# Attention and the FFN stage in one block: the first FFN steps placed among attention's last operations, and denominators of four tiles transposed and inverted together

## The edit

The barrier between attention and the last stage is gone: each engine goes from its last attention instruction to its first step of the last stage, with semaphores for the buffers. The last stage's buffers lie over attention's (slots of the ring of exponentials, the score rows, the projections' v buffer). The loads of block 0 are issued before the second to last attention store, those of block 1 between the last two. TensorE does step 0 of the last stage before the last values matmuls, and steps 1 and 2 ahead of the last 64 denominator matmuls, which now write bank 3; step 3 waits for the copy of that bank. VectorE does step 0 ahead of the last two sums of exponentials, and steps 1 and 2 between the last copy of outputs and the last copy of denominators. ScalarE makes one square root on a constant behind its last exponential. The denominators of four tiles (16 rows each) are loaded into one 128x128 tile by four transfers, transposed once in four steps, and inverted by one 64 columns wide reciprocal once in four steps, where before each step had a transpose and a 16 columns wide reciprocal. The work per tile is otherwise the same.

```diff
+    def den_bank(st):
+
+        return 3 if st == ITEMS * QB - 1 else out_bank(st % QB)
+
...
+        def last_stores():
+
             for h in range(2):
-                sp.wait_ge(a_store[h], (LAST * QB // 2) * 32 + 32)
-            attn_first, den_first, first_in = first
-            sp.dma_start(attn_first[:], dram["attn"][0, :, 0:BLK].rearrange("(c p) t -> p c t", p=P)).then_inc(first_in, 16)
-            sp.wait_ge(a_const, 5)
-            sp.dma_start(den_first[0:H, :], dram["den"][0:H, 0:BLK]).then_inc(first_in, 16)
+                sp.wait_ge(a_store[h], (LAST * QB // 2) * 32 + 32 + 32)
+            last_stage.load_first(sp)
+            store(LAST, QB - 2)
+            last_stage.load_second(sp)
+            store(LAST, QB - 1)
...
-            for qb in range(QB):
+            for qb in range(QB - 2):
                 store(LAST, qb)
-            finish_stores()
+            last_stores()
         for h in range(2):
             sp.wait_ge(a_store[h], ITEMS * QB // 2 * 32 + 32)
+        last_stage.load_rest(sp)
...
+        last_stage.wait_for_buffers(pool)
+        last_stage.rest(pool, last_stage.pool_step, 0)
...
-                    last = nc.tensor.matmul(banks[rows, out_bank(qb), cols], ones[:], part[:, h, cols],
+                    last = nc.tensor.matmul(banks[rows, 3 if split else out_bank(qb), cols], ones[:], part[:, h, cols],
...
+                    if it is LAST and qb == QB - 1 and kt == KT - 1 and half == 0:
+                        pe.wait_ge(a_prob, ITEMS * ITEM_UNITS - 2 + SLOTS)
+                        pe.wait_ge(a_dout, ITEMS * QB - 1 + 2)
+                        last_stage.pe_step(0, 0)
...
                 steps(scores, it + 1, phase + 1, 0, range(HEAD))
             else:
+                pe.wait_ge(a_out, ITEMS * QB)
+                last_stage.pe_step(0, 1)
+                last_stage.pe_step(0, 2)
                 for piece in range(len(DEN_TILES)):
                     denominators(it, QB - 1, piece)
+                pe.wait_ge(a_dout, ITEMS * QB + 2)
...
+        last_stage.rest(pe, last_stage.pe_step, 3)
...
+        last_stage.act_table(act)
+        last_stage.wait_for_buffers(act)
+        last_stage.rest(act, last_stage.act_step, 0)
+        last_stage.wait_for_outputs(act)
...
-            nc.vector.tensor_copy(den_sb[:, parity, :], banks[:, out_bank(parity), :]).then_inc(a_dout, 1)
+            nc.vector.tensor_copy(den_sb[:, parity, :], banks[:, den_bank(st), :]).then_inc(a_dout, 1)
...
                         continue
+                    if st == ITEMS * QB - 1 and kt == KT - 1:
+                        last_stage.wait_for_buffers(dve)
+                        last_stage.dve_step(0, 0)
...
         copy_out(ITEMS * QB - 1, 1)
+        last_stage.dve_step(0, 1)
+        last_stage.dve_step(0, 2)
         copy_den(ITEMS * QB - 1, 1)
...
+        last_stage.rest(dve, last_stage.dve_step, 3)
...
-    ident3 = sb("ident3", [P, P], FP32)
+    LAST_BLOCK = ITEMS * QB - 1
+    FREE_TILES = KT - 2
+
+    def slot(i):
+        return shared.probs[:, i]
...
-    x_in = sb("x_res", [P, 2, TPB, D], FP32)
-    attnT = [first[0], sb("attnT1", [P, DC, BLK], FP32)]
-    den_in = [first[1], sb("den_in1", [P, BLK], FP32)]
-    rden = sb("rden", [P, 2, H], FP32)
...
+    root = sb("root", [P, 1], FP32)
+    x_in = [early.v_out[:], slot(0)]
+    attnT = [sb("attnT0", [P, DC, BLK], FP32)[:], slot(1)]
+    den_in = [sb(f"den_in{k}", [P, P], FP32) for k in range(2)]
+    rden = sb("rden", [P, 2, TPB * H], FP32)
+    attn, res1 = slot(2)[:, 0:2], slot(2)[:, 2:4]
+    clipped, res2 = slot(3)[:, 0:2], slot(3)[:, 2:4]
+    y2 = slot(4)
+    yT_hi, yT_lo = early.yT_hi, early.yT_lo
+    y = rows32[:, Y_SLOTS:2 * Y_SLOTS]
...
     def aT_bank(s):
-        return banks[:, s % 2, :]
+        return banks[:, 4 + s % 2, :]
 
     def den_bank(s):
-        return banks[:, 6 + s % 2, 0:H]
+        return banks[:, 6 + s // TPB, 0:TPB * H]
 
     def yT_bank(s):
         return banks[:, 2 + s % 2, :]
 
     def ffn_bank(s):
-        return banks[:, 4 + s % 2, :]
+        return banks[:, s % 2, :]
...
+    def wait_for_buffers(engine):
+
+        engine.wait_ge(shared.a_pv, LAST_BLOCK * KT + FREE_TILES + P_RING)
+        for pair in range(2):
+            engine.wait_ge(shared.a_sum[pair], LAST_BLOCK * KT + FREE_TILES + P_RING)
...
+    def load_rows(sp, b, batch, column, k):
+        src = dram["attn"][bass.ds(batch, 1), :, bass.ds(column, BLK)]
+        sp.dma_start(attnT[k], src.rearrange("o (c p) t -> p (o c) t", p=P)).then_inc(f_in[k], 16)
+        for t in range(TPB):
+            src = dram["den"].rearrange("(n h) t -> n h t", n=N)[bass.ds(batch, 1), :, bass.ds(column + t * P, P)]
+            sp.dma_start(den_in[k][t * H:t * H + H, :], src.rearrange("o h t -> (o h) t")).then_inc(f_in[k], 16)
+        load_x(sp, b, k)
+
+    def load_first(sp):
+        sp.wait_ge(f_const, 3)
+        load_rows(sp, 0, 0, 0, 0)
+
+    def load_second(sp):
+        wait_for_buffers(sp)
+        load_rows(sp, 1, 0, BLK, 1)
...
+    def load_rest(sp):
         with sp.Fori(0, ROUNDS - 1) as r:
...
+            blocks = [sp.snap(r * 2 + 2 + i) for i in range(2)]
+            batches = [sp.snap((r * 2 + 2 + i) // QB) for i in range(2)]
+            columns = [sp.snap((r * 2 + 2 + i) % QB * BLK) for i in range(2)]
...
+                sp.wait_ge(f_res[0], blocks[i] * TPB + TPB)
+                load_rows(sp, blocks[i], batches[i], columns[i], i)
...
+    def pe_step(r, j):
+        t, s = tile(r, j, ATTN)
+        if t is not None:
+            k = s // TPB
+            cols = slice(s % TPB * P, (s % TPB + 1) * P)
+            if s % TPB == 0:
+                pe.wait_ge(f_in[k], r * 16 * (1 + TPB) + 16 * (1 + TPB))
+            pe.wait_ge(f_attn, t + 1)
+            if s % TPB == 0:
+                nc.tensor.transpose(banks[:, 6 + k, 0:P], den_in[k][:], ident3[:])
+            for c in range(DC):
+                last = nc.tensor.transpose(aT_bank(s)[:, c * P:(c + 1) * P], attnT[k][:, c, cols], ident3[:])
+            last.then_inc(f_aT, 1)
...
+    def act_table(act):
+        act.wait_ge(f_const, 1)
+        nc.scalar.activation(root[:], eps[:], ACT.Sqrt)
...
+            statistics(t, s, which, (res1, res2)[which], (2 * TPB, Y_SLOTS)[which])
+        attn_t, attn_s = tile(r, j, ATTN)
+        if attn_t is not None:
+            dve.wait_ge(f_aT, attn_t + 1)
+            dve.wait_ge(f_attn, attn_t + 1)
+            if attn_s % TPB == 0:
+                nc.vector.reciprocal(rden[:, attn_s // TPB], den_bank(attn_s)).then_inc(f_rden, 1)
+        for t, s, which in norms:
+            aggregate(t, s, which)
+        if attn_t is not None:
+
+            k, place = divmod(attn_s, TPB)
+            dve.wait_ge(f_rden, r * (PERIOD // TPB) + k + 1)
+            dve.wait_ge(f_res[0], attn_t + 1 - 2 + 2 * TPB)
+            nc.vector.tensor_tensor(attn[:, attn_s % 2].rearrange("p (h d) -> p h d", h=H),
+                                    aT_bank(attn_s).rearrange("p (h d) -> p h d", h=H),
+                                    rden[:, k, place * H:place * H + H].unsqueeze(2).to_broadcast([P, H, HD]), ALU.mult).then_inc(f_attn, 1)
...
-        first = (whole.enter_context(nc.sbuf_tensor("attnT0", [P, DC, BLK], FP32)),
-                 whole.enter_context(nc.sbuf_tensor("den_in0", [P, BLK], FP32)), whole.enter_context(nc.semaphore("f_in0")))
-        with ExitStack() as ctx:
-            attend(nc, ctx, dram, banks, ffn, first, early)
-        with ExitStack() as ctx:
-            normalise_and_ffn(nc, ctx, dram, x_blocks, ffn, first, banks, out_tiles)
+        shared = Shared(nc, whole)
+        last_stage = normalise_and_ffn(nc, whole, dram, x_blocks, ffn, shared, early, banks, out_tiles)
+        attend(nc, whole, dram, banks, ffn, shared, early, last_stage)
 
```

More of the change, by code:

```diff
@@ L15 @@
 from concourse import mybir
+from collections import namedtuple
 from contextlib import ExitStack
@@ L404, in _, with attend @@
                                     ALU.mult, ALU.add).then_inc(early.s_qrow, 1)
-def attend(nc, ctx, dram, banks, ffn, first, early):
+def attend(nc, ctx, dram, banks, ffn, shared, early, last_stage):
     wf_scaled = ffn[4]
@@ L594, in _ @@
         pool.wait_ge(a_const, 1)
-        nc.gpsimd.memset(first[1][:], 0.0).then_inc(a_const, 4)
+        last_stage.pool_constants(pool)
         pool.sem_inc(m_max, 2)
@@ L764, in _ @@
         act.sem_inc(a_dout, 2)
+        last_stage.act_credits(act)
         def item(it):
@@ L843, in _, with normalise_and_ffn @@
         copy_out(ITEMS * QB - 1, 1)
+        last_stage.dve_step(0, 1)
+        last_stage.dve_step(0, 2)
         copy_den(ITEMS * QB - 1, 1)
-def normalise_and_ffn(nc, ctx, dram, x, ffn, first, banks, out):
+        last_stage.rest(dve, last_stage.dve_step, 3)
+Stage = namedtuple("Stage", "load_first load_second load_rest pool_constants wait_for_buffers rest pool_step pe_credits pe_step "
```

(209 more changed lines are left out.)

77 lines of the change are left out of this document (7 added, 70 removed).

## The computation

```python
q, k, v = (x @ Wq.T, x @ Wk.T, x @ Wv.T)          # split into 16 heads
energy = jnp.einsum('nhqd,nhkd->nhqk', q, k)
attn = jax.nn.softmax(energy / jnp.sqrt(jnp.float32(hd)), axis=3)
out = jnp.einsum('nhql,nhld->nhqd', attn, v)
x = _layernorm(x + out)
w = (weights >= 0.0).astype(x.dtype) * 2.0 - 1.0
y = jnp.clip(jnp.einsum('bsi,oi->bso', x, w) * scale + bias, -100.0, 100.0)
x = _layernorm(x + y)
```

## Where the time went without the edit

| | |
|---|---|
| median of 3 runs | 2722.1 us (2721.2 to 2722.92) |
| time of the profiled execution | 2722.26 us |
| its span in the trace | 2720.1 us |
| TensorE busy | 2686.5 us (99%) |
| VectorE busy | 2332.4 us (86%) |
| ScalarE busy | 2260.7 us (83%) |
| GpSimd busy | 505.0 us (19%) |
| chain that ended last, TensorE's share | 78% |

### Profiler output for the unedited kernel

The page is one execution under the profiler, slowest core; times in us unless marked ns, Lnnn a source line. Parts: engine busy times, 40 slices in busy tenths (PEclk is TensorE's granted clock), DMA queues, the critical chain, the costliest instruction groups (busy, mean ns, idle before and its releaser), DMA issues.

```text
span 2720.1 us, 92190 instructions
## 1 busy us (share of the span) xinstructions
PE 2686.5 (99%) x38720; PEld 1566.2 (58%) x38720; DVE 2332.4 (86%) x2751; ACT 2260.7 (83%) x2726; POOL 505.0 (19%) x533
## 2 busy tenths in 40 slices
PE   9999999999999999999999999999999999989998
PEld 8888888744444444444444444444444444447887
DVE  7444444389999999999999999999999999979998
ACT  5333333399999999999999999999999999975665
POOL 1000000011111111111111111111111111115665
PEclk9999999999999999999999999999999999999999
DMA  6555555568686777868677686777868677655553
GB/s 231 191 194 192 186 186 186 197 145 167 132 173 137 167 154 153 171 126 175 137 161 166 139 172 133 168 153 154 172 127 175 137 165 159 141 137 187 190 188 136
DMA packets 244281, 446.23 MB, mean 164 GB/s; under 512 B 18626, under 2 KB 133314, under 8 KB 241732
## 3 DMA queue, kind: packets, MB, share of 16 engines
q0 software_dynamic: 55008, 200.30, 39.4%
q1 hardware_dynamic: 179108, 222.61, 25.6%
q10 hardware_dynamic: 9792, 17.83, 1.7%
HBM read 122.43 MB, written 117.96 MB: 88 GB/s over the span
## 4 chain that ended last, share of the span: by engine, by line
PE 78%; issue 1%; DVE 0%; ACT 0%; DMA 0%; POOL 0%; SPq 0%; ACTq 0%; POOLq 0%; DVEq 0%
PE banks L637 34%; PE banks L669 33%; PE banks L1021 6%; PE banks L690 2%; PE banks L1010 1%; PE banks L1003 1%; PE banks L1017 1%; PE banks L1004 0%; ACT y L1039 0%; DVE partial L835 0%; DMA den_in<-scratch_den 0%; DVE stats L1084 0%; DVE clipped L1108 0%; ACT L1035 0%; POOL res L985 0%
## 5 line engine op out<-in xcount | busy, mean ns | idle before, releaser
L780 ACT ACTIVATE probs<-banks 128x1024 f32<-128x1024 f32 x2048 | 1877.7, 1815 | 4.8 <-PE banks L637 4.8
L637 PE MATMUL banks<-score_rows 97*32 97x512 f16 x16384 | 1257.7, 382 | 3.9 <-POOL den_in L595 3.9
L669 PE MATMUL banks<-probs,v_keys 128*32 128x256 f32 x16384 | 1248.8, 379 | 0.5 <-ACT probs L780 0.5
L835 DVE TENSOR_TENSOR partial<-partial,probs 128x1024 f32<-128x1024 f32 x896 | 1038.7, 1220 | 0.0
L669 PEld LDWEIGHTS banks<-probs,v_keys 128*32 128x32 f32 x16384 | 504.9, 110 | 411.5 <-ACT probs L780 0.9
L637 PEld LDWEIGHTS banks<-score_rows 97*32 97x32 f16 x16384 | 342.7, 95 | 520.0 <-ACT probs L780 430.8
L609 POOL DMA_DIRECT2D total<-partial x382 | 328.8, 862 | 1546.6 <-DVE partial L835 1490.2
L831 DVE TENSOR_TENSOR partial<-probs 128x1024 f32<-128x1024 f32 x384 | 453.4, 1221 | 11.3 <-ACT probs L780 2.6
L356 DVE TENSOR_TENSOR qk_lo<-banks,qk_hi 128x512 f16<-128x512 f32 x128 | 88.4, 690 | 241.5 <-ACT qk_hi L311 241.5
L311 ACT ACTIVATE qk_hi<-banks 128x512 f16<-128x512 f32 x128 | 76.0, 595 | 185.1 <-PE banks L228 185.1
L228 PE MATMUL banks<-xT_hi,w_hi 128*128 128x512 f32 x512 | 197.5, 390 | 0.0
(11 more groups left out here) (95 smaller groups left out, 2078.6 us busy)
## 6 DMA issues: line engine op xcount, KB each, us to landing
total<-partial POOLq DMA_DIRECT2D x382, 512.0 KB, 6.4
scratch_q_raw<-qk_raw SPq DMA_DIRECT2D x16, 1024.0 KB, 5.7
scratch_k_raw<-qk_raw SPq DMA_DIRECT2D x16, 1024.0 KB, 5.7
scratch_v<-v_out SPq DMA_DIRECT2D x16, 1024.0 KB, 5.2
score_rows<-scratch_q_hi SPq DMA_DIRECT2D x128, 128.0 KB, 3.3
score_rows<-scratch_k_hi SPq DMA_DIRECT2D x128, 128.0 KB, 3.7
v_keys<-scratch_v SPq DMA_DIRECT2D x64, 256.0 KB, 5.3
scratch_attn<-wf_scaled SPq DMA_DIRECT2D x64, 256.0 KB
```

The source lines that it names most:

```text
L637: last = nc.tensor.matmul(scores_of(phase, unit)[part, i, :], k_rows[:, h, keys], q_rows[:, h, qb * BLK:(qb + 1) * BLK], start=True, stop= ...
L669: last = nc.tensor.matmul(banks[rows, out_bank(qb), cols], v_keys[:, kt, rows], probs[:, kt % P_RING, h, cols], start=(kt == 0 and part == ...
L780: nc.scalar.activation(probs[:, kt % P_RING, heads, :], scores_of(it % SLOTS, qb * UNITS + u), ACT.Exp, scale=SCALE / GAIN ** 2).then_inc( ...
L835: nc.vector.tensor_tensor(into, into, probs[:, kt % P_RING, heads], ALU.add).then_inc(a_sum[pair], 1)
```

## A guess before measuring

The prediction took TensorE, busy 239.91 of 240 us in the steady stretch, to set the pace. It summed 2722.1 - 11.5 (join) - 5.1 (steps) = 2705.5 us, expected between 2699 and 2712.

## Measured

The kernel needs nearly the same time, 0.36% less.

The changed kernel takes 2713.02 us (median of 7 runs, 2712.49 to 2713.86) beside 2722.92 us (7 runs, 2721.2 to 2723.85) of the kernel before on the same chip: ratio 0.9964, 95% interval 0.9954 to 0.9973. That is 9.9 us less by the medians. The profiled execution took 2713.02 us, with a span of 2711.2 us, 8.9 us less than before.

A forecast was written before the change was run, and what follows sets the result against it.

The forecast's parts named there:

- 11.5 us for the join: Between attention and the last stage: first FFN matmul 12.5 us earlier, counted as 11.5 us after TensorE's possibly low clock.
- 5.1 us for the steps: Last stage: the denominators' transpose, 0.10 to 0.11 us on TensorE, goes in 48 of 64 steps, saving 5.1 us.
- what would remain between attention and the first FFN matmul: Step 0's delay 1 us; steps 1 and 2 about 4; denominator matmuls 3.6; copy, step 3's statistics, transposes about 4.
- the clock, for which a microsecond was set aside: TensorE's clock, 0.61 around the old join, may stay low when FFN matmuls begin, giving back a microsecond or so.
- step 0 delay the copy of outputs by 1 us: At the join, VectorE's step 0 of the last stage delays the copy by some 1 us.
- priced the transpose: Last stage, TensorE: 0.54 us between starts of two transpose groups, four take 0.44; the denominators' transpose costs 0.10 to 0.11.
- VectorE has fewer reciprocals and so does not become the limit: Last stage: VectorE, busy 229.81 of 240 us, loses reciprocals too, so TensorE keeps setting the pace.
- predicted strongest rival: VectorE limits 64 last-stage steps, each 0.35 us longer, 22 us in all: 2728 us; slower was given 0.01.

## Afterwards

### Why the prediction was wrong in size: why the time fell, and why by less

**The main cause.** The kernel became 9.9 us faster (8.9 us by the spans of the two traces) because the last stage no longer waits for the loads of its first block and for the end of attention, and because 48 transposes of denominators are gone. The first FFN matmul comes 7.0 us earlier (2451.26 us instead of 2458.28), and the stage behind it is 1.9 us shorter (259.94 us instead of 261.82). In the kernel before, TensorE waited for the denominators of the first block (engine, line, what it waited for: us in total, times, longest):

```profile
PE banks L1003 <- DMA den_in<-scratch_den: 7.2, 1, 7.2
```

and behind the 6.26 us in which x landed came GpSimd's first residual addition, from which the chain went on:

```profile
2446.94 1.27 POOL res L985
```

Neither wait is there after the change; GpSimd's first addition starts at 2430.92 us. With the join of the stages (the barrier gone, the loads early) kept, but a transpose and a 16 columns wide reciprocal in every step again, the kernel took 2716.4 us, 7.2 us less than the kernel before beside it, and the stage behind the first FFN matmul took 261.81 us. So the join gives the larger part, and the batching 1.9 us. No run puts the barrier, the late loads or the load of the root's table back alone, so how much of the join's gain belongs to each is not shown.

**The direction was right and both gains are there, but each term was too large, because a cost was left out of it.** The prediction took 11.5 us for the join and 5.1 us for the steps, to 2705.5 us, and the measured 2713.0 us lies outside its range of 2699 to 2712. With the two costs described next taken away (the skip over untaken code on TensorE and the 64 columns wide reciprocal), and GpSimd's first addition held back, which alone changed nothing, the kernel took 2705.88 us.

**The step that failed at the join: a wait that the old barrier had hidden.** The prediction listed what would remain between attention and the first FFN matmul, by the lengths of instructions, and assumed that TensorE goes straight from attention's last denominators to step 3 of the last stage. Between the two lies the end of an If: attention's program exists twice on TensorE, and the copy that is not taken lies behind the one that is. In the changed kernel TensorE stands still there:

```profile
2442.85 3.92 issue
```

"issue" with no releaser, on the engine that sets the end, is an entry to ask about. The view of the transfers in 2442.1 to 2446.8 us shows one packet of the queue that loads instructions:

```profile
q8 instruction: 1, 0.02, 1.2%
```

With the untaken copy and its branch left out of TensorE's program the hole was 0.04 us, no such packet stood in it, and the kernel took 2708.63 us, 4.4 us less. With both copies kept and only their places swapped the hole was 0.28 us, and the idle time at the other end of the If, ahead of attention, grew from 4.05 to 7.88 us, so that this kernel gained nothing over the changed one (2716.8 us). Both say that the hole is the skip over the untaken code. The Trainium skill, page "Runtime: NRT & Kernel Launch", section "Instruction fetch mechanics", says that a taken branch whose target is not in the current window forces a transfer of the target's page before execution goes on; this case's traces agree, with 3.92 us for one skip at the join. The kernel before has the same skip, and two such packets in TensorE's idle time there (2436.1 to 2443.3 us); but that engine waited 7.2 us for the first block's denominators anyway, so by the trace the skip was covered and its profile did not name it. No run leaves the skip out of the kernel before. When the loads went off the path, the skip stepped into their place. Without it 3.62 us pass from the end of the copy of denominators to the first FFN matmul instead of 8.41; 3.9 of these 4.8 us are the hole. The rest fits TensorE's clock, which was granted at 0.62 of full speed in the 7 us after the copy, when the engine was busy for 3.04 of them, and at full speed without the hole (busy for 5.51), where four transposes took 0.67 us instead of 1.11. With the skip gone the way from attention's last sums to the first FFN matmul is 11.1 us shorter than before the change (19.99 us instead of 31.10), close to the 11.5 us of the prediction. Its missing term is the skip; that the rest fits so well is in part luck, as the copy of outputs ended 2.2 us later instead of 1, and the clock, for which a microsecond was set aside, was at full speed behind the copy.

**The smaller error at the join.** The prediction let step 0 delay the copy of outputs by 1 us; it ended 2.2 us later. The wide reciprocal and the scaling took 1.2 us, and the two sums behind them 3.42 us instead of 2.35, because GpSimd's first addition ran beside them. With that addition held back behind the copy the sums took 2.35 us and the addition 1.26 us instead of 1.99. The page "GPSIMD Engine Reference" of the Trainium skill, section "1. Specifications", says that GpSimd shares its SBUF interfaces with VectorE and contends with its instructions of two SBUF inputs, which these sums are; the trace agrees. It cost nothing in the end: held back, the addition made the statistics late, and the time stayed at 2713.08 us.

**The step that failed in the stage: busy time taken for slack.** The prediction priced the transpose rightly: without it two groups of transposes follow at 0.44 us instead of 0.54. It then said that VectorE has fewer reciprocals and so does not become the limit. Fewer is true, and the wrong question. One reciprocal of 64 columns takes 0.54 us, one of 16 columns 0.24 us, and VectorE does it between the clip, which TensorE's last result releases, and the mean and variance that the normalisation needs; the rows that this gives are what TensorE transposes in the next step. That path has little to spare: in a step with no wide reciprocal on it the rows were ready at 2562.18 us and transposed from 2562.42, and in the next one, with it, TensorE stood for 0.28 us until they were ready. The wide reciprocal puts 0.30 us into it in every fourth step, and the step behind it took 4.00 or 4.18 us instead of 3.91. So a round of the loop, eight steps, saved 0.27 us instead of the 0.64 us of six transposes. With four narrow reciprocals instead, which are more work for VectorE, all steady steps without the common transpose took 3.89 to 3.93 us, a round 31.53 us, and the kernel 2710.63 us, 2.4 us less; the stage was then 4.5 us shorter than before the change, near the 5.1 us predicted. Why the step behind step 0 lost more (0.27 us) than the one behind step 4 (0.09 us) stays open.

**What the predicted strongest rival said.** It had VectorE as the limit of all 64 steps, 0.35 us each, through the new buffers and longer waits, and a kernel at 2728 us. VectorE did hold up steps, but two in eight, at 0.36 us in all, and through the wide reciprocal.

### What to carry to other kernels

When a wait is taken off the path, look at what else lay inside it: an idle stretch is put down to what ended last, and the end of an If on the limiting engine, 3.9 us here, is named by no row as long as something longer covers it. Batching small operations saved busy time here but made one step's longest path longer; on an engine that hands results back within a step, keep the operation split, or put the wide one where nothing of this step waits for it, and batch only on the engine that sets the pace. And read steady stages by the starts of one instruction per step: TensorE showed 99.8% busy (239.41 of 240 us) over a stretch in which steps of 4.00 and 4.18 us stood among those of 3.91.

### What the runs showed of the hardware

- A skip over an unrolled, untaken path cost TensorE 3.92 us with everything else ready (3.62 to 3.85 us in the three other kernels that had it there), with one instruction packet (0.02 MB) in the stretch; with the skip gone 0.04 us. Ahead of attention the idle time was 4.05 us with the taken path first, 2.71 us with no branch, and 7.88 us with the taken path behind the other; after the 7.88 us the granted clock was 0.50 over 10 us.
- VectorE's float32 addition of 128x1024 with two SBUF inputs took 1.71 us beside a GpSimd addition and 1.18 us without it; GpSimd's addition of 128x512 took 1.99 and 1.26 us.
- VectorE's reciprocal of 128x64 from PSUM took 0.54 us, of 128x16 0.24 us.
